# Two buffers of turned query latents, low query parts two steps ahead, and bulk loads on ScalarE's queue in an attention, MLP and convolution block

## What was changed

The turned query latents `ql1` and `ql2` get a second buffer, chosen by the batch's parity, and `split_q` waits for the queries of the batch before the last instead of the last. The low parts of the queries (`q_rest`) are computed at the end of VectorE's step for two steps on, not at the start for one step on. The loads of bases, of x and of output weights, and the stores of spline rows, are issued from ScalarE's queue instead of SyncE's, `load_taps` in step 7 and `rows` in step 0 of the next batch. The second batch's transposes and splits move behind the key scores of step 3, the output joins come one step later, `split_q` and `q_split` change places on ScalarE, and the last four steps have their key scores behind values and output. Two waits are added, on VectorE and on GpSimd, ahead of weights at the start.

```diff
@@ -130,8 +130,8 @@
         cosT = one(attn, "cosT", [P, TT, ROPE])
         sinT = one(attn, "sinT", [P, TT, ROPE])
         xaT = pair(attn, "xaT", [P, KT, SEQ])
-        ql1 = pair(attn, "ql1", [P, SEQ])
-        ql2 = one(attn, "ql2", [P, SEQ], F32R)
+        ql1 = pair(attn, "ql1", [P, 2, SEQ])
+        ql2 = one(attn, "ql2", [P, 2, SEQ], F32R)
         zq = one(attn, "zq", [P, TT, QL])
         xn = one(attn, "xn", [P, TT, HID])
...
@@ -369,6 +369,8 @@
             def query(t, dq, bank=Q):
 
                 idx = dq % PAIRS
+                par = (t.b + dq // PAIRS) % 2
+                z_hi, z_lo, z2 = ql1[0][:, par, :], ql1[1][:, par, :], ql2[:, par, :]
                 if idx == 0:
                     t.need(pe, f_lo, 5, 5 * (dq // 8) + (5 if dq else 4))
                 if t.b == 0 and dq in (0, 4):
...
@@ -379,9 +381,9 @@
                     t.need(pe, qnope_done, 8, dq)
                 for j in range(2):
                     h, cols = 2 * idx + j, bank[:, j * SEQ:(j + 1) * SEQ]
-                    f32r_matmul3(pe, cols, Wq1[0][:, h, :], Wq1[1][:, h, :], ql1[0][:], ql1[1][:], True, False)
-                    pe.matmul(cols, lhsT=Wq2s[:, h, :], rhs=ql2[:], start=False, stop=False, skip_group_check=True)
-                    last = pe.matmul(cols, lhsT=Wq2l[:, h, :], rhs=ql2[:], start=False, stop=True, skip_group_check=True)
+                    f32r_matmul3(pe, cols, Wq1[0][:, h, :], Wq1[1][:, h, :], z_hi, z_lo, True, False)
+                    pe.matmul(cols, lhsT=Wq2s[:, h, :], rhs=z2, start=False, stop=False, skip_group_check=True)
+                    last = pe.matmul(cols, lhsT=Wq2l[:, h, :], rhs=z2, start=False, stop=True, skip_group_check=True)
                 last.then_inc(q_full, 1)
 
...
@@ -466,9 +468,6 @@
                     turn_k(t, 1)
                 if s == 3 and 1 <= b < NB - 1:
                     turn_q(t, 1)
-                if n == 3:
-                    turn_k(t, 1)
-                    turn_q(t, 1, U)
                 if n + 1 < LAST:
                     row_scores(n + 1, 0)
                     row_scores(n + 1, 1)
@@ -477,21 +476,26 @@
                     key_scores(n, 1)
                 if n + LEAD < LAST:
                     query(t, s + LEAD)
-                if 0 < n < LAST and n % 2 == 0:
+                if 0 < n < LAST - 4 and n % 2 == 0:
                     key_scores(n, 0)
                     key_scores(n, 1)
+                if n == PAIRS // 2 + 2:
+                    join_output(3)
                 if n % 2 == 0 and 0 <= n // 2 - 1 < GROUPS:
                     values(n // 2 - 1)
                 if n % 2 == 0 and 0 <= (n - 6) // 2:
                     output((n - 6) // 2)
-                if 0 < n < LAST and n % 2 == 1:
+                if 0 < n < LAST and (n % 2 == 1 or n >= LAST - 4):
                     key_scores(n, 0)
                     key_scores(n, 1)
+                if n == 3:
+                    turn_k(t, 1)
+                    turn_q(t, 1, U)
                 if n == 1:
                     latents(t, 1, 0)
                     latents(t, 1, 1, O)
-                if 2 <= n <= PAIRS // 2 + 1:
-                    join_output(n - 2)
+                if 3 <= n <= PAIRS // 2 + 1:
+                    join_output(n - 3)
                 if s == 4 and b + 2 < NB:
                     turn_x(t, 2)
...
@@ -643,10 +647,10 @@
 
             def split_q(t, dj, bank=F, sooner=0):
                 t.need(act, f_full, 5, 5 * dj + 5 - sooner)
-                if dj:
-                    t.need(act, q_full, 8, 8)
-                copy(ql1[0][:], bank[:, 0:SEQ])
-                copy(ql2[0:QK2, :], bank[0:QK2, SEQ:2 * SEQ]).then_inc(f_hi, 1)
+                t.need(act, q_full, 8, 8 * (dj - 1))
+                par = (t.b + dj) % 2
+                copy(ql1[0][:, par, :], bank[:, 0:SEQ])
+                copy(ql2[0:QK2, par, :], bank[0:QK2, SEQ:2 * SEQ]).then_inc(f_hi, 1)
 
             def query_weights_rope(g):
...
@@ -693,6 +697,31 @@
                 for w in range(3):
                     last = copy((rows_s if m == 0 else sprod)[:, w, :], basis_s[:, m, :], scale=ctrl_s[:, w, m:m + 1])
                 last.then_inc(tap_mul, 1)
+
+            def load_taps(b):
+
+                if b > 0:
+                    act.wait_ge(tap_mul, b * TAPS)
+                act.dma_start(basis_s[:].rearrange("p m c -> p (m c)"), basis[b]).then_inc(basis_loaded, 16)
+                act.dma_start(ctrl_s[:], ctrl[b]).then_inc(basis_loaded, 16)
+
+            def rows(b):
+
+                if b == 0:
+                    act.wait_ge(bo_kept, PAIRS // 2)
+                act.wait_ge(tap_add, (b + 1) * (TAPS - 1))
+                act.dma_start(Wn[:, :, b, :], rows_s[:]).then_inc(rows_kept, 16)
+
+            def next_x(b):
+
+                tiles = slice(b * TT, (b + 1) * TT)
+                act.dma_start(X[:, :].rearrange("p (t d) -> p t d", d=HID)[:, tiles, :],
+                              x.rearrange("t p d -> p t d")[:, tiles, :]).then_inc(x_loaded[b], 16)
+
+            def output_heads(r):
+
+                heads = slice(4 * r, 4 * r + 4)
+                act.dma_start(wo_s[:, heads, :], wo[:, heads, :]).then_inc(o_loaded[r], 16)
 
             def q_nope(t, dq, bank=Q):
                 t.need(act, q_full, 8, dq + 1)
@@ -719,38 +748,51 @@
                     split_x(t, 1)
                 if s == 2 and 1 <= b < NB - 1:
                     split_k(t, 1)
+                if 4 <= n <= PAIRS // 2 + 2:
+                    output_weights(n - 4)
+                if n + 2 < LAST:
+                    q_split(n + 2)
+                if n < 4:
+                    output_heads(n)
+                if n == 1:
+                    next_x(2)
+                if s == 5 and b + 3 < NB:
+                    next_x(b + 3)
+                if s == 0 and b >= 1 and n < LAST:
+                    rows(b - 1)
                 if s == 3 and 1 <= b < NB - 1:
                     split_q(t, 1)
-                if n == 3:
-                    split_k(t, 1)
-                    split_q(t, 1, U)
-                if 3 <= n <= PAIRS // 2 + 2:
-                    output_weights(n - 3)
-                if n + 2 < LAST:
-                    q_split(n + 2)
                 if s == 5 and b + 2 < NB:
                     split_x(t, 2)
                 if n + LEAD < LAST:
                     q_nope(t, s + LEAD)
+                if n == PAIRS // 2 + 2:
+                    output_weights(3)
+                if s == 7 and n + 1 < LAST:
+                    load_taps(b + 1)
                 if s == 2 and b >= 1 and b + 2 < NB:
                     x_norm(t, 2)
                 taps = [m for m in range(TAPS) if n < LAST and tap_step(b, m) == s]
                 for m in taps:
                     if n % 2 == 0 and s > 0:
                         tap_products(t, m)
-                if 0 < n < LAST and n % 2 == 0:
+                if 0 < n < LAST - 4 and n % 2 == 0:
                     exps(n, 0)
                     exps(n, 1)
                 if n % 2 == 0 and 0 <= n // 2 - 1 < GROUPS:
                     u_copy(n // 2 - 1)
-                if 0 < n < LAST and n % 2 == 1:
+                if 0 < n < LAST and (n % 2 == 1 or n >= LAST - 4):
                     exps(n, 0)
                     exps(n, 1)
                 for m in taps:
                     if n % 2 == 1 or s == 0:
                         tap_products(t, m)
                 if n == 3:
+                    split_k(t, 1)
+                    split_q(t, 1, U)
                     x_norm(t, 2)
+                if n == LAST - 1:
+                    rows(NB - 1)
                 if n == LAST:
                     split_mx(Step(0, 0), 0, 0)
...
@@ -790,6 +832,7 @@
             query_weights_rope(0)
             query_weights(0, 0)
             query_weights(0, 1)
+            load_taps(0)
             split_q(t0, 0, ST0, 1)
             split_k(t0, 0, 1)
...
@@ -875,8 +918,9 @@
 
             def split_q(t, dj, bank=F, sooner=0):
                 t.need(dve, f_hi, 3, 3 * dj + 3 - sooner)
-                minus(ql1[1][:], bank[:, 0:SEQ], ql1[0][:])
-                minus(ql2[QK2:P, :], bank[0:QK2, SEQ:2 * SEQ], ql2[0:QK2, :]).then_inc(f_lo, 1)
+                par = (t.b + dj) % 2
+                minus(ql1[1][:, par, :], bank[:, 0:SEQ], ql1[0][:, par, :])
+                minus(ql2[QK2:P, par, :], bank[0:QK2, SEQ:2 * SEQ], ql2[0:QK2, par, :]).then_inc(f_lo, 1)
 
             def query_weights(g, part):
...
@@ -891,6 +935,7 @@
 
                 heads = slice(0, HG)
                 dve.wait_ge(wqr_hi, 1)
+                dve.wait_ge(z_done, 2)
                 minus(Wq1[1][:, heads, KVL:P], wqr1_s[:, heads, :], Wq1[0][:, heads, KVL:P])
                 minus(Wq2l[0:QK2, heads, KVL:P], wqr2_s[0:QK2, heads, :], Wq2s[0:QK2, heads, KVL:P]).then_inc(wqr_lo[0], 1)
...
@@ -955,20 +1000,17 @@
                 b, s = divmod(n, PAIRS)
                 t = Step(b, b)
                 more = b + 2 < NB
-                if n + 1 < LAST:
```

(38 more changed lines are left out.)

## The program it belongs to

```python
x = x + attn(layernorm(x)); x = x + ffn(layernorm(x))
x = x + conv(layernorm(x)); x = x + ffn(layernorm(x))
# attn
q_latent = layernorm(h @ q_a_w.T, q_a_ln_w, q_a_ln_b)
q_nope = (q_latent @ q_b_w.T).reshape(B, S, 16, 128)
q_rope = rope((q_latent @ q_rope_w.T).reshape(B, S, 16, 64))
kv_mixed = h @ kv_a_w.T
kv_latent, k_rope = layernorm(kv_mixed[..., :64], ...), rope(kv_mixed[..., 64:])
k_nope, v = split((kv_latent @ kv_b_w.T).reshape(B, S, 16, 256))
scores = einsum(cat(q_nope, q_rope), cat(k_nope, k_rope)) / sqrt(192)
return einsum(softmax(scores), v).reshape(B, S, 2048) @ o_w.T
# ffn: gate_w, up_w, down_w are built from control points by a cubic spline
return (silu(h @ gate_w.T) * (h @ up_w.T)) @ down_w.T
```

## The kernel as it stood

| | us |
|---|---|
| time, median of 3 runs (lowest to highest) | 774.65 (772.13 to 776.79) |
| the profiled execution's own time | 771.42 |
| its span in the profile | 769.2 |
| TensorE busy | 732.6 (95%) |
| VectorE busy | 473.8 (62%) |
| ScalarE busy | 364.6 (47%) |
| GpSimd busy | 281.2 (37%) |
| TensorE idle from 0 to 60 us | 11.0 |
| TensorE idle from 60 to 400 us (most of the attention steps) | 21.0 |
| TensorE idle from 400 us to the end | 4.4 |

### Its profile

One profiled execution on the slowest core, in us unless ns is written; L12 is line 12 of the kernel. 1 busy time (PEld: TensorE's weight loads), 2 busy tenths in 40 slices (PEclk: granted clock), 3 DMA queues, 4 the chain that ended last, 5 costly groups with the idle time before them and its releaser, 6 DMA issues.

```text
span 769.2 us, 12510 instructions
## 1 busy us (share of the span) xinstructions
PE 732.6 (95%) x4260; PEld 598.6 (78%) x4260; DVE 473.8 (62%) x840; ACT 364.6 (47%) x696; POOL 281.2 (37%) x250
## 2 busy tenths in 40 slices
PE   8779999899999999999889999999999999999997
PEld 8766767676776866766568888888788888888886
DVE  5788868787786867866746353534565664536233
ACT  3548566666657657465754233332233333333221
POOL 7676767576675766564732000000001000000000
PEclk9999999999999999999999999999999999999999
DMA  9143424224142232414201300000000000000000
GB/s 303 27 118 83 110 54 119 45 67 119 37 125 54 59 105 50 109 46 115 55 15 49 138 1 1 0 0 1 1 1 0 1 1 0 28 1 27 1 28 28
DMA packets 51785, 40.79 MB, mean 53 GB/s; under 512 B 32401, under 2 KB 40209, under 8 KB 51601
## 3 DMA queue, kind: packets, MB, share of 16 engines
q1 hardware_dynamic: 51584, 39.75, 19.1%
q10 hardware_dynamic: 144, 0.33, 0.1%
HBM read 26.16 MB, written 2.23 MB: 37 GB/s over the span
## 4 chain that ended last, share of the span: by engine, by line
PE 87%; DVE 7%; issue 4%; POOL 1%; ACT 0%; DVEq 0%; SPq 0%; ACTq 0%; POOLq 0%
PE ps L83 20%; PE ps L84 20%; PE ps L85 19%; PE ps L439 8%; PE ps L422 7%; PE ps L396 3%; PE ps L295 3%; DVE Qt L926 2%; PE ps L384 1%; DVE negmax L907 1%; PE ps L383 1%; PE ps L301 1%; PE ps L589 1%; DVE QT_lo L813 1%; PE ps L330 1%
## 5 line engine op out<-in xcount | busy, mean ns | idle before, releaser
L1057 DVE SCALAR_TENSOR_TENSOR htmp<-ps,silu 128x512 f32<-128x512 f32 x64 | 44.3, 692 | 141.0 <-PE ps L85 131.5
L907 DVE TENSOR_REDUCE negmax<-ps 128x4 fp32r<-128x1024 f32 x64 | 78.2, 1222 | 62.8 <-PE ps L396 62.0
L1257 POOL TENSOR_TENSOR mrstd<-mvare,half 128x4 f32<-128x4 f32 x12 | 16.4, 1367 | 265.7 <-DVE mvare L1034 265.7
L626 ACT ACTIVATE H_hi<-htmp 128x512 fp32r<-128x512 f32 x80 | 50.6, 632 | 128.2 <-DVE htmp L1057 128.2
L774 ACT ACTIVATE silu<-ps 128x512 f32<-128x512 f32 x80 | 47.8, 598 | 106.4 <-PE ps L85 106.4
L1170 POOL TENSOR_TENSOR Qt<-Qt,turned 128x512 f32<-128x512 f32 x64 | 83.3, 1301 | 30.5 <-issue 19.9
L1218 POOL TENSOR_TENSOR rows_s<-rows_s,sprod 128x768 f32<-128x768 f32 x40 | 75.3, 1882 | 44.2 <-ACT sprod L626 44.2
L675 ACT ACTIVATE E<-ps 128x512 f32<-128x512 f32 x128 | 72.4, 591 | 20.7 <-PE ps L85 15.7
L926 DVE TENSOR_TENSOR Qt<-ps,cs_s 64x1024 f32<-64x1024 f32 x63 | 77.4, 1228 | 2.9 <-PE ps L384 1.0
L84 PE MATMUL ps<-Wd_lo,H_hi 128*128 128x256 f32 x256 | 72.4, 283 | 0.0
L85 PE MATMUL ps<-Wd_hi,H_lo 128*128 128x256 f32 x256 | 72.4, 283 | 0.0
(11 more groups left out here) (164 smaller groups left out, 1863.9 us busy)
## 6 DMA issues: line engine op xcount, KB each, us to landing
rB<-rdram SPq DMA_DIRECT2D x64, 128.0 KB, 3.0
turned<-Qt SPq DMA_DIRECT2D x126, 64.0 KB, 2.0
basis_s<-in_basis SPq DMA_DIRECT2D x8, 768.0 KB, 4.3
Wn<-rows_s SPq DMA_DIRECT2D x8, 384.0 KB, 5.7
X<-in_x SPq DMA_DIRECT2D x8, 256.0 KB, 3.2
QT_hi<-negmax SPq DMA_DIRECT2D x128, 1.0 KB, 2.0
wo_s<-in_wo SPq DMA_DIRECT2D x4, 512.0 KB, 4.0
out_x<-X SPq DMA_DIRECT2D x4, 512.0 KB, 2.9
```

What stands on the lines that cost most here:

```text
L626: return act.activation(dst, src, ACT.Copy, **kw)
L907: dve.tensor_reduce(negmax[:, n % 2, :, :], ps[:, 0:2, :].rearrange("p i (j k) -> p i j k", k=SEQ), AX.X, ALU.max, negate=True).then_inc(m ...
```

## Expected

TensorE, busy 95% of the 769.2 us span, was taken as the bound. Terms 5 + 6 + 2 + 1 = 14 us, less 2 for returning waits, gave 774.65 - 12 = 762.6 us; 756 to 769 in 8 of 10 cases.

## Measured

New time over old: 1.0055, so slower.

The changed kernel takes 778.21 us (median of six runs, 773.73 to 779.61) against 773.16 us for the kernel before (six runs beside it): ratio 1.0055, 95% interval 1.0032 to 1.0079. It is slower, by half a per cent. The profiled executions took 779.61 us (span 777.8) and 771.42 us (span 769.2).

What follows compares the result with a forecast made beforehand.

Steps and rivals of the forecast that it cites:

- The step that failed: Key scores in a batch's second step: bulk on ScalarE's queue no longer precedes the row maxima; seven 1.08 us waits, 6 us kept.
- Two latent buffers, the query issued in step 4 of a batch: Rotary product before the next query: VectorE's subtractions need not wait 0.70 us for ScalarE; 0.8 us per batch, six times, 5 us.
- The start: TensorE's 3.2 us wait for value weights ahead of the output join: later join, transposes behind key scores; 2 us.
- The end: Last steps: key scores put behind values and output fill perhaps 1 us of the gap.
- The rival in the prediction: ScalarE stalls on loads and stores, delaying low parts 1 us in some ten steps: 779 us; slower given 0.05.

## Review

### Why the prediction was wrong

The forecast was 762.6 us, 12 us faster; the change made the kernel 0.55% slower. The direction was wrong, and one step did it.

**The step that failed** was that on ScalarE's queue neither the issue nor the transfer of the bulk data (the 768 KB basis load and the 384 KB store of spline rows, once a batch) stands ahead of the row maxima, so that 6 us of waits in the second step of a batch, step 1, would be won. The issue no longer did, but the transfer did. SyncE's single queue had held the two back until the row maxima of the batch's first step, step 0, had gone (with the two transfers back there, these maxima leave 3.7 us ahead of the load and land in 2.5 us). ScalarE's queue has no such order: at the batch start that was followed it sends the load 0.4 us before those maxima, the DMA engines are full for 4 us, and the 1 KB lands in 5.2 us instead of 2.1. The key scores of step 0 then wait 17.0 us over seven batches, where they had waited 2.4 us: 14.6 us lost. The 6.5 us of step 1 did vanish, but five waits of 0.60 us, 3.0 us, appeared in step 2. So it was 11 us worse where 6 us better was forecast.

The 3.0 us are not a matter of bytes, as they stay (3.4 us) with five sixths of the load left out. They come in each run without the waits of step 1 and are absent with the two transfers on SyncE's queue; that the wait of step 1 had hidden them is likely, and no run shows it alone.

The prediction also put the wait in step 1 down to the late issue of the maxima, 2.6 us behind the reduce. In the trace SyncE issued the end of the bulk transfers for 0.9 us of these and the spread of the inverse sums for 1.5 us, and then the maxima needed 4.0 us to land, beside the same bulk data. So the collision was there before. One step earlier it costs more, because less of TensorE's work lies under it: 3.5 us between the end of the reduce and the key scores, against 6.2 us with the weighted values and the output product in between. The key scores could start 6.4 us behind the reduce, sooner than the 7.3 us before, and still TensorE waited 2.87 instead of 1.08 us. This is read from the two traces at one batch start; no run moved the products.

The main cause, bulk data on the DMA engines at the moment when the row maxima of step 0 need them, is shown by four runs. With the two transfers put back on SyncE's queue and all else changed, the kernel took 761.16 us (ratio 0.9839 to the kernel before). With these two moved and nothing else, it took 783.93 us (ratio 1.0116). With five sixths of the load's bytes left out and every instruction in place, it took 755.9 us (ratio 0.9764). With the same bytes on ScalarE's queue but, at six of the seven batch starts, issued after the maxima of step 0 have landed, it took 764.89 us (ratio 0.9866).

The Trainium skill, DMA: Bandwidth & Descriptors, section Issuing engines are not separate DMA queues, says that DMAs started by different engines run on the same 16 DMA engines and interleave, and that starting them on several engines saves only the time to initiate them. This case's trace agrees: the DMA share was 1.00 with both queues in use, and the 1 KB of the other queue took 5.2 us.

**The clock was left out of the sum.** In the changed kernel the granted clock halved behind four of the seven idle stretches at batch starts; from 276 to 282 us, for example, its mean was 0.72 of full clock, and 0.57 from 372 to 378 us. TensorE was busy 736.7 us for the same matmuls that took 732.6 us before and 728.9 us with the two bulk transfers back on SyncE's queue (mean granted clock 0.986, 0.996 and 0.997). So of the 20.5 us between the spans of the two changed variants (777.8 and 757.3), 12.7 us are idle time and 7.8 us, about two fifths, are slower matmuls. The kernel before has such falls too, at the start and at the end (0.86 from 48 to 60 us and from 390 to 402 us).

**Two latent buffers, the query issued in step 4 of a batch.** Forecast: with a second buffer VectorE need not wait for ScalarE's split, and TensorE's wait for the query bank gets 0.8 us shorter at each of six queries, 5 us. The mechanism was right: the wait went from 1.12 to 0.57 us, six times, 3.3 us in all, and it kept its 1.12 us in the run that moved the two bulk transfers alone and so kept the single buffer. The size was off: 0.55 instead of 0.8 us, as VectorE still has the maxima, two subtractions and the rotary product in a row (reduce from 297.35, product ended at 300.83, query at 300.93), and TensorE has nothing left to do 0.57 us before that.

**The start.** Forecast: 2 us of TensorE's wait of 3.2 us for the value weights, as the output join comes a step later. That wait went, but TensorE waits again in steps 3 and 4 (0.72 + 0.44 + 1.05 + 0.37 + 2.23 = 4.8 us), the last of them 2.23 us for the low part of the split latents, whose transposes now stand behind the key scores. Idle time from 0 to 60 us was 11.0 and is 10.7 us: 0.3 instead of 2 us.

**The end.** Forecast: 1 us from key scores behind values and output. The last four steps, 60 to 63, had 4.7 us of waits and have 0.7: 4 us, four times as much.

**The rival in the prediction**, that ScalarE stalls in its own order and so delays the low parts, was not what happened: with all its issues in place and fewer bytes the kernel was 17.9 us faster than before. The time given with it, 779 us, lies next to the measured 778.21 us by luck.

The rest of the change, without the two bulk transfers, was worth 12.6 us (773.79 - 761.16). That this is near the 12 us forecast for all of it is luck, as the terms are others: about 3 us from the two buffers, 4 us at the end, nothing from step 1, and 732.6 - 728.9 = 3.7 us of faster matmuls. What stays open is why the two parts do not add up: moving the bulk costs 10.1 us in the kernel before, and 17 us (778.21 - 761.16, not measured side by side) in the changed one. Part of it is that TensorE's busy time grew by 4.8 us in the first and 7.8 us in the second of the profiled executions; nothing was run to tell more.

### What to carry to other kernels

Moving a large transfer to another engine's queue takes away the order that the old queue gave it: ask which small transfer on the critical path it will now run beside, and look in the trace for the small one's time to landing, not just for its issue. Look also at how much of the busiest engine's work lies between the moment when the small transfer can leave and the moment when it is needed: the same collision is cheap in one step and dear in the next. If the bulk can go anywhere in a long stretch, issue it behind the event that shows the small transfer has landed, whichever queue it is on. When a wait is taken away, price the waits it was hiding, and when a new one appears on TensorE, look at the granted clock behind it.

### What the runs showed of the hardware that was not expected

Two transfers of 1 KB, issued 0.4 and 1.0 us behind the first of two bulk transfers on another queue, landed in 5.2 us (median of two), about as long as the bulk itself (4.5 and 6.2 us), against 2.1 us for the median and 2.5 us where it was issued 3.7 us ahead. A queue of its own gave it no precedence: behind the same bulk data on the same queue, issued 3.5 us after the first of it, it had taken 4.0 us.

Idle stretches of TensorE of 1.93 to 3.80 us cost more than their length, as the clock fell from 2.4 to 1.2 GHz behind several of them, but not behind all: no fall followed the waits of 1.82, 2.21 and 2.09 us at the second, third and sixth batch starts. The windows of the changed kernel around the longest (3.80 us, ended at 371.55), TensorE alone (length, busy, granted clock, DMA share, GB/s):

```profile
366.00:372.00 6.00, 2.20 (x16) 0.86 0.78 208
372.00:378.00 6.00, 6.00 (x16) 0.57 0.28 67
```

The matmuls of a kind took 0.63 us each there and 0.40 us at full clock. Only 16 matmul records stand in the 6 us from 372, with TensorE busy throughout; the other stretches of 6 us in which it was busy throughout at full clock have 31 to 43 between 60 and 400 us.
